# Recurrent and second products in column tiles of 32 outputs beside two expert layers

## The chip, the cores and the metric

The kernel runs on one core of one Trainium2 chip (trn2). The metric is the device time in microseconds of one execution of the whole program. The kernel before takes 599.69 us as the median of three runs (597.16 to 599.95).

## The reference

The input is x of shape (8, 128, 128): 1024 tokens of 128 numbers. Four blocks follow each other; each adds the output of a mixture of experts to x, and the input of each mixture is made by a conditioning step. Two of these conditioning steps are recurrences over the 128 time steps, with 8 sequences side by side:

```
# layer 1: a GRU, over t = 0..127, h is 8 x 128
z = sigmoid(xz[t] + h @ U_z + vz);  r = sigmoid(xr[t] + h @ U_r + vr)
hh = tanh(xh[t] + (r * h) @ U + vh);  h = (1 - z) * h + z * hh
# layer 3: an RNN
h = tanh(xw[t] + h @ Wh)
# mixtures of layers 1 and 2: 8 experts, hidden size 512, two of 8 chosen per token
y = sum over e of comb[:, e] * (gelu(x @ W1[e] + b1[e]) @ W2[e] + b2[e])
```

All 8 experts are computed for all tokens and weighted. Everything is fp32.

## The kernel before, in words

The tokens are worked on in 4 chunks of 32 time steps x 8 sequences = 256 tokens. Each chunk passes layer 0 (units "C" and "F"), layer 1 (units "A"), layer 2 (units "B") and layer 3. The list UNITS puts these units into slots, one unit to a slot; a unit of "A" or "B" is half an expert: two blocks of 128 hidden features. From slot A_START (line 57) on, the units of layers 1 and 2 take the slots, 128 in all (16 units x 4 chunks x 2 layers).

TensorE (PE) works through one written-out order (from line 1594). All its products go through `mm` (line 1596), so all matmul records carry line 1597. In each slot of layers 1 and 2 (loop at line 1918) the order is:

- `gru_gates_of`: two products of the GRU step, 128 x 128 weights gru_u against the state h, 128 x 8, plain fp32, into the banks ZR and HH;
- `project`: the up products of the slot's unit, two blocks of 128 features. Each is three products in the reduced format fp32r (`mm3`, line 1599: high x high, low x high, high x low), 256 columns each, into U;
- `gru_cand_of`: the candidate product of the GRU, gru_u against rh, 128 x 8, plain fp32, into HH;
- in the last 32 slots that hold recurrences, two RNN steps (`rnn_step`, rnn_w against h3, 128 x 8, plain fp32, into ZR) instead of the three GRU products, one before `down` and one after;
- a few small products of routing and biases in some slots (`logits`, `sums_l0`, `layer_bias`, `l2_pre`, `l2_inner`);
- `down`, which calls `down_layer` (line 1763) for the unit of two slots before: the second products, 128 x 128 weights l1_dn or l2_dn against gated (256 columns), plain fp32, into Y.

96 of the 128 GRU steps lie in slots of layers 1 and 2 (one a slot), the first 32 in layer 0's slots (loop at line 1895). Of the RNN's 128 steps 64 lie beside layers 1 and 2, and 64 inside layer 3 (`l3`, line 1940). ACT, DVE and POOL turn the products of a recurrence into the next state; PE waits for it on the semaphores gru_h, gru_rh and rnn_h.

Of the kernel before, what the change touches and what calls it, by code (L numbers as in the profile page):

```python
# [11 lines left out]
P = 128  # L12
B, T, D = 8, 128, 128
CT = 32
CHUNKS = T // CT
N = CT * B
# [5 lines left out]
Q = F // P  # L22
R = 16
DA = 64
LU = E * Q // 2
RSQRT2 = 0.5 ** 0.5

# [145 lines left out]
def at(start, n):  # L175

    return slice(start, start + n)
# [19 lines left out]
def adaln_ffn_program(nc, a, out):  # L197
    with ExitStack() as ctx:
# [23 lines left out]
        rnn_w = sb("rnn_w", [P, 2, D])  # L222
# [23 lines left out]
        h3 = sb("h3", [P, B + T * B])  # L246
# [10 lines left out]
        gated = sb("gated", [P, 4, 512])  # L257
# [3 lines left out]
        rh = sb("rh", [P, B])  # L261
# [43 lines left out]
        with ExitStack() as early:  # L305
# [12 lines left out]
            gru_u = sb("gru_u", [P, 3, D], scope=early)  # L318
# [85 lines left out]
        Y = [psum("Y0"), psum("Y1")]  # L404
        M = [psum("M0"), psum("M1")]
        ZR = psum("ZR")
# [1188 lines left out]
        def _(pe):  # L1595
            def mm(out, lhsT, rhs, start=True, stop=True, shared=False):
                return nc.tensor.matmul(out, lhsT, rhs, start=start, stop=stop, skip_group_check=shared)  # L1597

            def mm3(out, lhsT, rhs, first, last, shared=False):

                mm(out, lhsT[0], rhs[0], first, False, shared)
                mm(out, lhsT[1], rhs[0], False, False, shared)
                return mm(out, lhsT[0], rhs[1], False, last, shared)
# [76 lines left out]
                    mm(bank, pair_w[:, g * D:(g + 1) * D], sel_pair[:, :], g != 2, False, True)  # L1680
                    mm(bank, gru_w[:, g, :], x1[:, at(chunk * N, N)], False, False, True)

            def gru_gates_of(step):
                if step == 0:
                    pe.wait_ge(gru_scaled, 1)
                else:
                    pe.wait_ge(gru_h, step)
                if step == 0:
                    pe.wait_ge(pair_ready, 1)
                if step % CT == 0:  # L1690
                    pe.wait_ge(m_free, m_of("f", step // CT) + 1)
                    gru_inputs(step // CT)
                h = h_states[:, at((step - 1) % CT * B, B)]
                for g in (1, 0):
                    mm((ZR, HH)[g][:, at(step % CT * B, B)], gru_u[:, g, :], h, False, False, True).then_inc(gru_zr, 1)

            def gru_cand_of(step):
                pe.wait_ge(gru_rh, step + 1)
                mm(HH[:, at(N + step % CT * B, B)], gru_u[:, 2, :], rh[:, :], False, False, True).then_inc(gru_hh, 1)

            def rnn_inputs(c):
                if c:
# [1 line left out]
                pe.wait_ge(summed[1], c + 1)  # L1704
                mm(ZR[:, 0:N], rnn_w[:, 0, :], x3[:, at(c * N, N)], True, False, True)

            def rnn_step(step):
                if step:
                    pe.wait_ge(rnn_h, step)
                mm(ZR[:, at(step % CT * B, B)], rnn_w[:, 1, :], h3[:, at(step * B, B)], False, False, True).then_inc(rnn_pre, 1)  # L1710


            def wait_hidden(n):
# [49 lines left out]
            def down_layer(n):  # L1763

                stream, i, k = unit(n)
                j = filled_by(stream, i, k)
                cols = at(i // 2 % 2 * N if i < 12 else 0, N)
                pe.wait_ge(ga_full, made_by_act(n))
                if i in SETS:
                    pe.wait_ge(y_free, j - 1)  # L1770
                if (i, k) == (0, 0):
                    pe.wait_ge(ld_dn[stream == "B"], 32 - 16 * (stream == "B"))
                e = i // 2
                w = l2_dn[:, e, :, :] if stream == "B" else (l1_dn_first, l1_dn_last)[e // 4][:, e % 4, :, :]
                for h in range(2):
                    q = 2 * (i % 2) + h
                    last = mm(Y[j % 2][:, cols], w[:, q, :], gated[:, n % 4, at(h * N, N)], q == 0, q == Q - 1)
                if i in SET_ENDS:
                    last.then_inc(y_full, 1)

# [114 lines left out]
            for n in range(A_START):  # L1895
                for quarter in range(4):
                    gates, cand_step = beat(n, quarter)
                    if gates is not None:
                        gru_gates_of(gates)
                    if cand_step is not None:  # L1900
                        gru_cand_of(cand_step)
                    if quarter < 2:
                        project(n, (quarter,))
                    else:
                        if quarter == 2:
                            sums_l0(n)
                        down(n - 2, (quarter - 2,))
                if n == 0:
                    turn_rest()
                if n == 1:  # L1910
                    router_c()
                if n == MID_SLOT:
                    later_set_up()
                if n == MID_SLOT + 1:
                    address_set_up()
                if n == MID_SLOT + 4:
                    score_set_up()
            for n in range(A_START, SLOTS):
                rnn = rnn_steps(n)
                for step in gru_steps(n):  # L1920
                    gru_gates_of(step)
                logits(n)
                project(n)
                for step in gru_steps(n):
                    gru_cand_of(step)
                for step in rnn[:1]:
                    if step % CT == 0:
                        rnn_inputs(step // CT)
                    rnn_step(step)
                sums_l0(n)  # L1930
                layer_bias(n)
                l2_pre(n)
                down(n - 2)
                for step in rnn[1:]:
                    rnn_step(step)
                l2_inner(n)
                l3_first(n)


            def l3(c, step, route_next):  # L1940
                m0, y0 = M0_L3 + c * M_L3, Y0_L3 + c * Y_L3

                for n, (e, q) in enumerate(L3_UPS, 1):
                    if e % 2 == q == 0:
                        if c:
                            pe.wait_ge(scaled_all, (c - 1) * (E3 // 2) + len(POOL_FIRST) + e // 2 + 1)
                        else:
                            pe.wait_ge(*low_of(e // 2))
                    last = mm3(U[q // 2][:, q % 2 * N:(q % 2 + 1) * N], [w[:, e, q * P:(q + 1) * P] for w in l3_up],
                               [x[:, e, :] for x in scaled], e == q % 2 == 0, e == E3 - 1, True)  # L1950
                    if q % 2 == 1 and e == E3 - 1:
                        last.then_inc(u_full, 1)
                    if n % 3 == 0:
                        step(n // 3 - 1)
                    if n == 8 and route_next:
                        l3_scores(c + 1, m0, M[1])
                pe.wait_ge(l3_ready, 2 * c + 2)
                wait_m(m0 + 1 if route_next else m0)
                pe.wait_ge(third_ready, c + 1)
                for i in range(TILES):  # L1960
                    mm(M[0][:, i * D:(i + 1) * D], dwT_third[:, i * P:(i + 1) * P], l3_b2[:, :], True, False)
                    last = mm(M[0][:, i * D:(i + 1) * D], x3_c[:, i * P:(i + 1) * P], ident[:, :], False, True)
                last.then_inc(m_full, 1)
                n = 0
                for j, (i, e0, count) in enumerate(down_groups(c)):
                    pe.wait_ge(y_free, y0 + j - 1)
                    if c == i == 0:
                        pe.wait_ge(w2_split, e0 + count)

                    for q in range(2 * Q):  # L1970
                        hid, w = (hid3[0], (0, 1)) if q < Q else (hid3[1], (0,))
                        if j == 0 and q % 2 == 0:
                            pe.wait_ge(l3_hid_hi if q < Q else l3_hid_all, 2 * c + q % Q // 2 + 1)
                        b = q % Q
                        hid = hid[:, b // 2, (b % 2) * N + i * P:(b % 2) * N + (i + 1) * P]
                        for side in w:
                            last = mm(Y[j % 2][:, 0:count * D].rearrange("p (e d) -> p e d", e=count), hid,
                                      l3_dn[side][:, at(e0, count), b, :], q == side == 0, q == 2 * Q - 1)
                        if q == 2 * Q - 1:
                            last.then_inc(y_full, 1)  # L1980
                        if q % 2 == 1:
                            n += 1
                            if n % 3 != 0:
                                step(16 + n - n // 3 - 1)

            pe.wait_ge(w1_split, E3)
            for c in range(2):
                rnn_inputs(c + 2)
                l3(c, lambda s, c=c: rnn_step((c + 2) * CT + s), True)
            l3(2, idle, True)  # L1990
            l3(CHUNKS - 1, idle, False)

# [25 lines left out]
```

## Time and profile before

| | before |
|---|---|
| median of three runs, us | 599.69 |
| span of the profiled execution, us | 597.6 |
| PE busy, us (share) | 586.4 (98%) |
| PE weight loads busy, us (share) | 540.9 (91%) |
| DVE busy, us (share) | 336.0 (56%) |
| ACT busy, us (share) | 287.3 (48%) |
| matmul records | 4002 |
| granted TensorE clock, mean | 1.000 |

The span runs from the first to the last instruction of the profiled execution; its own time is not recorded beside the span. PE stands for the passes of TensorE, PEld for its weight loads, which overlap passes. A pass is pipelined and its end is modelled, so the duration of one record is longer than the distance from one pass to the next; prices are read from distances between starts. All instructions are counted on one core, and the times of rows are in us from the span's start.

### The profile page before, as it was taken

Reading aid. Unit: us, or ns where it says so; the run is one execution under the profiler, and the core shown is the slowest. Engines: PE = TensorE matmul, PEld = TensorE weight load, DVE = VectorE, ACT = ScalarE, POOL = GpSimd, SP = SyncE. Lnnn points to the kernel's source line nnn. Section 1 sums busy time; section 2 is a strip of 40 time slices with the busy share of each in tenths; the row PEclk is TensorE's granted clock in tenths of the full one; section 3 lists DMA queues with packets and bytes.
Section 4 is the critical chain, followed back from the end, with each engine's and each line's share of the span. In section 5 each row is a group of like instructions: output and inputs, shape, how many; then the busy total and the mean of one; then the engine's idle time right before and its main releaser. Section 6 shows DMA issues by size and latency. Waiting matters only on the chain.

```text
span 597.6 us, 11463 instructions
## 1 busy us (share of the span) xinstructions
PE 586.4 (98%) x4002; PEld 540.9 (91%) x4002; DVE 336.0 (56%) x1070; ACT 287.3 (48%) x955; POOL 137.6 (23%) x468
## 2 busy tenths in 40 slices
PE   8989999999999999999999999999999999999997
PEld 8779888899999999999999999989999899898996
DVE  3784645764554354454644555379795763775414
ACT  2466655655655455555555566666733323312210
POOL 3236233212222222222222220000211321312410
PEclk9999999999999999999999999999999999999999
DMA  9999900002001111001020021380503002002000
GB/s 251 310 318 130 79 5 1 2 2 72 1 1 32 43 36 38 1 5 68 5 69 2 0 73 69 75 141 2 177 1 107 6 6 108 4 6 106 10 0 10
DMA packets 55315, 35.45 MB, mean 59 GB/s; under 512 B 29993, under 2 KB 48985, under 8 KB 54745
## 3 DMA queue, kind: packets, MB, share of 16 engines
q1 hardware_dynamic: 52848, 33.93, 24.1%
q10 hardware_dynamic: 2408, 0.78, 0.7%
q8 instruction: 32, 0.52, 0.4%
q14 instruction: 27, 0.21, 0.1%
HBM read 34.06 MB, written 0.64 MB: 58 GB/s over the span
## 4 chain that ended last, share of the span: by engine, by line
PE 88%; DVE 7%; issue 2%; ACT 2%; POOL 1%; DVEq 0%; POOLq 0%
PE Y L1597 36%; PE U L1597 33%; PE ZR L1597 8%; PE HH L1597 8%; PE M L1597 3%; DVE acc_a L976 2%; DVE cmp_a L968 0%; ACT L816 0%; PE M L1613 0%; DVE rh L976 0%; DVE h L1077 0%; ACT cand_keep L781 0%; DVE acc_b L976 0%; DVE l_x_lo L968 0%; DVE h_gru L1060 0%
## 5 line engine op out<-in xcount | busy, mean ns | idle before, releaser
L803 ACT ACTIVATE gated<-U,b1T 128x256 f32<-128x256 f32 x256 | 106.7, 472 | 0.0
L1597 PE MATMUL U<-l_x_hi,l_up_hi 128*128 128x256 f32 x256 | 83.4, 326 | 0.0
L1060 DVE TENSOR_TENSOR_SCAN h_gru<-blend,cand_keep 128x16 f32<-128x16 f32 x128 | 25.2, 197 | 96.4 <-ACT cand_keep L781 83.5
L685 POOL TENSOR_SCALAR blend<-zr_s 128x8 f32<-128x8 f32 x128 | 26.5, 207 | 216.7 <-ACT zr_s L777 216.7
L785 ACT ACTIVATE h<-ZR,rnn_b 128x8 f32<-128x8 f32 x128 | 34.3, 268 | 78.5 <-PE ZR L1597 76.9
L1597 PE MATMUL U<-l_x_lo,l_up_hi 128*128 128x256 f32 x256 | 72.0, 281 | 0.0
L1597 PE MATMUL U<-l_x_hi,l_up_lo 128*128 128x256 f32 x256 | 71.6, 280 | 0.0
L1597 PE MATMUL Y<-gated,l_dn 128*128 128x256 f32 x256 | 69.6, 396 | 0.0
L781 ACT ACTIVATE cand_keep<-HH 128x8 f32<-128x8 f32 x128 | 22.9, 179 | 91.9 <-PE HH L1597 91.7
L1597 PE MATMUL U<-scaled_hi,l_up_hi 128*128 128x256 f32 x192 | 57.5, 299 | 0.0
L1597 PE MATMUL U<-scaled_lo,l_up_hi 128*128 128x256 f32 x192 | 54.2, 282 | 0.0
L1597 PE MATMUL U<-scaled_hi,l_up_lo 128*128 128x256 f32 x192 | 54.1, 282 | 0.0
L1597 PEld LDWEIGHTS HH<-h_gru,gru_u 128*128 128x128 f32 x256 | 46.5, 190 | 6.6 <-DVE h_gru L1060 1.0
L1597 PEld LDWEIGHTS ZR<-h,rnn_w 128*128 128x128 f32 x256 | 43.3, 189 | 6.9 <-ACT h L785 2.5
L1597 PEld LDWEIGHTS U<-l_x_hi,l_up_lo 128*128 128x128 f32 x256 | 48.7, 190 | 0.1
L1597 PEld LDWEIGHTS U<-l_x_hi,l_up_hi 128*128 128x128 f32 x256 | 48.6, 190 | 0.1
L1597 PEld LDWEIGHTS U<-l_x_lo,l_up_hi 128*128 128x128 f32 x256 | 48.1, 188 | 0.0
L976 DVE SCALAR_TENSOR_TENSOR acc_a<-Y,mix,acc_a 128x128 f32<-128x128 f32 x96 | 33.7, 351 | 24.7 <-PE Y L1597 22.0
L1597 PEld LDWEIGHTS Y<-gated,l_dn 128*128 128x128 f32 x256 | 44.0, 191 | 3.8 <-issue 0.2
L1597 PEld LDWEIGHTS HH<-rh,gru_u 128*128 128x128 f32 x256 | 39.1, 188 | 9.1 <-DVE rh L976 7.5
L1597 PE MATMUL ZR<-h_gru,gru_u 128*128 128x8 f32 x256 | 47.1, 256 | 0.0
L1597 PE MATMUL HH<-rh,gru_u 128*128 128x8 f32 x256 | 39.5, 227 | 2.0 <-DVE rh L976 1.5
(280 smaller groups left out, 1363.0 us busy)
## 6 DMA issues: line engine op xcount, KB each, us to landing
l_bc<-dw SPq DMA_DIRECT2D x4, 1536.0 KB, 6.3
stage<-L_ffn_W_dram SPq DMA_DIRECT2D x4, 768.0 KB, 15.4
w_raw<-L_ffn_W_dram SPq DMA_DIRECT2D x12, 256.0 KB, 5.5
l_bc<-dmix SPq DMA_DIRECT2D x9, 256.0 KB, 3.8
l_bc<-dmix SPq DMA_DIRECT2D x3, 768.0 KB, 5.2
l_up_raw<-L_ffn_W_dram SPq DMA_DIRECT2D x1, 2048.0 KB, 11.7
l_up_raw<-L_ffn_w_dram SPq DMA_DIRECT2D x1, 2048.0 KB, 13.4
l_weighted<-dmix SPq DMA_DIRECT2D x3, 512.0 KB, 4.7
```

The lines of the kernel that those rows point to most:

```text
L685: nc.gpsimd.tensor_scalar(z_part, zr_s[:, 0, :], 0.5, 0.5, ALU.mult, ALU.add)
L781: nc.scalar.activation(cand, HH[:, at(N + step % CT * B, B)], ACT.Tanh).then_inc(gru_cand, 1)
L785: nc.scalar.activation(h3[:, at((step + 1) * B, B)], ZR[:, at(step % CT * B, B)], ACT.Tanh, bias=rnn_b[:, 0:1]).then_inc(rnn_h, 1)
L803: last = nc.scalar.activation(gated[:, n % 4, h * N:(h + 1) * N], U[n % 2][:, h * N:(h + 1) * N], ACT.Gelu, bias=b1T[:, col:col + 1])
L976: return v.scalar_tensor_tensor(out=out, in0=in0, scalar=scalar, in1=in1, op0=op0, op1=op1)
L1060: v.tensor_tensor_scan(out=h_gru[:, at(step % CT * 2 * B, 2 * B)], data0=blend[:, :], data1=cand_keep[:, :], initial=0.0, op0=ALU.mult, op ...
L1597: return nc.tensor.matmul(out, lhsT, rhs, start=start, stop=stop, skip_group_check=shared)
```

## The change

Products that had 128 outputs (the columns of the weights, which become partitions of the result) are split into four products of 32 outputs each. They write to the partitions 0 to 31, 32 to 63, 64 to 95 and 96 to 127 of the same columns of the same bank, with the same right-hand side. This is done for the GRU and RNN steps in the slots from A_START on, and for the second products of layers 1 and 2. The GRU steps ahead of A_START and the RNN steps in layer 3 pass width 128 and remain one product. The up products remain as they are.

```diff
+TILE_M = 32
+            def thin(bank, cols, w, rhs, width=TILE_M):
+
+                for col in range(0, P, width):
+                    last = mm(bank[at(col, width), cols], w[:, at(col, width)], rhs, False, False, True)
+                return last
-            def gru_gates_of(step):
+            def gru_gates_of(step, width):
...
-                    mm((ZR, HH)[g][:, at(step % CT * B, B)], gru_u[:, g, :], h, False, False, True).then_inc(gru_zr, 1)
-
-            def gru_cand_of(step):
+                    thin((ZR, HH)[g], at(step % CT * B, B), gru_u[:, g, :], h, width).then_inc(gru_zr, 1)
+
+            def gru_cand_of(step, width):
                 pe.wait_ge(gru_rh, step + 1)
-                mm(HH[:, at(N + step % CT * B, B)], gru_u[:, 2, :], rh[:, :], False, False, True).then_inc(gru_hh, 1)
+                thin(HH, at(N + step % CT * B, B), gru_u[:, 2, :], rh[:, :], width).then_inc(gru_hh, 1)
-            def rnn_step(step):
+            def rnn_step(step, width=TILE_M):
...
-                mm(ZR[:, at(step % CT * B, B)], rnn_w[:, 1, :], h3[:, at(step * B, B)], False, False, True).then_inc(rnn_pre, 1)
+                thin(ZR, at(step % CT * B, B), rnn_w[:, 1, :], h3[:, at(step * B, B)], width).then_inc(rnn_pre, 1)
...
-                    last = mm(Y[j % 2][:, cols], w[:, q, :], gated[:, n % 4, at(h * N, N)], q == 0, q == Q - 1)
+                    for col in range(0, P, TILE_M):
+                        last = mm(Y[j % 2][at(col, TILE_M), cols], w[:, q, at(col, TILE_M)], gated[:, n % 4, at(h * N, N)],
+                                  q == 0, q == Q - 1)
...
-                        gru_gates_of(gates)
+                        gru_gates_of(gates, P)
...
-                        gru_cand_of(cand_step)
+                        gru_cand_of(cand_step, P)
...
-                    gru_gates_of(step)
+                    gru_gates_of(step, TILE_M)
...
-                    gru_cand_of(step)
+                    gru_cand_of(step, TILE_M)
...
-                l3(c, lambda s, c=c: rnn_step((c + 2) * CT + s), True)
+                l3(c, lambda s, c=c: rnn_step((c + 2) * CT + s, P), True)
```

## Rows read from the trace of the kernel before

**Rows 1.** The page: busy us, share, count; and the granted clock by slice.
```profile
PE 586.4 (98%) x4002; PEld 540.9 (91%) x4002; DVE 336.0 (56%) x1070; ACT 287.3 (48%) x955; POOL 137.6 (23%) x468
...
PEclk9999999999999999999999999999999999999999
```

**Rows 2.** Table by stretch: the stretches of GRU and of RNN beside the layers.
```profile
core 0: us, PE busy (x) PEld busy (x) DVE busy (x) ACT busy (x) POOL busy (x), PEclk, DMA share, GB/s
125.00:353.00 228.00, 227.25 (x1599) 214.36 (x1598) 114.84 (x452) 128.38 (x499) 53.64 (x282) 1.00 0.09 29
353.00:430.00 77.00, 76.41 (x519) 71.76 (x517) 49.48 (x128) 50.53 (x159) 2.08 (x9) 1.00 0.39 90
```

**Rows 3.** Chain of waits, 300 to 306 us: start, us, what.
```profile
300.40 0.86 PE Y L1597 x4
...
302.42 0.12 PE HH L1597 x2
302.54 0.97 PE Y L1597 x4
303.50 0.12 PE HH L1597 x2
303.63 0.22 PE ZR L1597 x2
303.85 0.82 PE U L1597 x6
```

**Rows 4.** Groups by line and form, PE, 115 to 437 us.
```profile
L1597 PE MATMUL Y<-gated,l_dn 128*128 128x256 f32 x256 | 69.6, 396 | 0.0
...
L1597 PE MATMUL HH<-rh,gru_u 128*128 128x8 f32 x200 | 30.1, 223 | 0.7 <-DVE rh L976 0.5
L1597 PE MATMUL HH<-h_gru,gru_u 128*128 128x8 f32 x200 | 28.5, 215 | 0.0
L1597 PE MATMUL ZR<-h,rnn_w 128*128 128x8 f32 x128 | 19.0, 221 | 0.0
```

**Rows 5.** Timeline of all engines, 302 to 304.5 us: start, us, what.
```profile
302.14 0.28 PE L1597 MATMUL U<-l_x_lo,l_up_hi 128*128 128x256 f32 x1
302.14 0.31 PEld L1597 LDWEIGHTS HH<-rh,gru_u 128*128 128x128 f32 x2
...
302.37 0.73 PEld L1597 LDWEIGHTS Y<-gated,l_dn_first 128*128 128x128 f32 x4
302.39 1.11 PE L1597 MATMUL Y<-gated,l_dn_first 128*128 128x256 f32 x4
...
302.58 0.18 ACT L781 ACTIVATE cand_keep<-HH 128x8 f32<-128x8 f32 x1 [0.76 <-PE HH L1597]
...
302.79 0.19 DVE L1060 TENSOR_TENSOR_SCAN h_gru<-blend,cand_keep 128x16 f32<-128x16 f32 x1 [0.99 <-ACT cand_keep L781]
...
303.13 0.41 PEld L1597 LDWEIGHTS HH<-h_gru,gru_u 128*128 128x128 f32 x2
```

**Rows 6.** Timeline of PE in the set-up, 24.9 to 28.5 us.
```profile
25.19 0.27 PE L1660 MATMUL M<-ident,l_v 128*128 128x128 f32 x1
25.30 0.27 PE L1661 MATMUL M<-ident,l_w_in 128*128 128x128 f32 x1
25.50 0.84 PE L1597 MATMUL M<-gru_c,cond_tok 128*40 128x384 f32 x2
...
27.78 0.43 PE L1597 MATMUL M<-ident,b_in 64*128 64x64 f32 x2
```

**Rows 7.** Timeline of the weight loads, 24.9 to 28.5 us.
```profile
25.50 0.15 PEld L1597 LDWEIGHTS M<-gru_c,cond_tok 128*40 128x40 f32 x2 [0.17 <-issue]
26.27 0.73 PEld L1597 LDWEIGHTS U<-h,l_up 128*128 128x128 f32 x4 [0.62 <-DVE silu L976]
...
28.14 0.19 PEld L1597 LDWEIGHTS M<-ident,l_u_in 36*64 36x64 f32 x2
```

**Rows 8.** Groups of weight loads by form, whole span: count, busy us, mean ns.
```profile
L1597 PEld LDWEIGHTS HH<-rh,gru_u 128*128 128x128 f32 x256 | 39.1, 188 | 9.1 <-DVE rh L976 7.5
...
L1597 PEld LDWEIGHTS M<-ident,l_u_in 36*64 36x64 f32 x2 | 0.2, 130 | 0.1
L1597 PEld LDWEIGHTS M<-gru_c,cond_tok 128*40 128x40 f32 x2 | 0.2, 114 | 0.2 <-issue 0.2
```

## The prediction

> **What bounds the kernel now.** I read the page first: TensorE is busy nearly all of the span, its weight loads too, and no other engine comes near [rows 1]. Then the table by stretch: between 125 and 430 us, where layers 1 and 2 run and where the change lies, PE is busy 303.7 of 305.0 us at granted clock 1.00 (2.4 GHz) [rows 2]. So in that stretch time is the sum of what TensorE does, and idle time of other engines is worth nothing. The chain of waits then shows one slot, the unit that repeats: a candidate product of the GRU, four passes of second products (Y), two gate products, six passes of up products (U), in all 2.25 us [rows 3]. That chain consists of PE alone.
>
> Next I ask what one product costs. A plain fp32 product shows as two pairs of a weight load and a pass: the 100 GRU steps in the window give 200 records per product, and 128 second products of layer 2 give 256 [rows 4]. Inside a slot there are two prices. Four Y passes follow each other at 0.86 / 4 = 0.216 us where nothing delays the second [rows 3]; a U pass over the same 256 columns, in fp32r, takes 0.82 / 6 = 0.14 [rows 3], so a plain fp32 pass streams them at well under that rate, and the next load hides beneath it. A recurrent product has only 8 columns, so its pass is short and the loads set the pace: the two loads of a candidate take 0.31 us together, one of them 0.19, so the second starts 0.12 after the first at 302.14, and Y's first load at 302.37 [rows 5, 8]: about 0.11 us each, 0.22 us per product.
>
> The recurrences themselves are nearly on time: after the candidate, ACT's tanh starts at 302.58 and the state's scan at 302.79, done at 302.98, while the gates load at 303.13 [rows 5]. Whatever lengthens PE's part of a slot only gives these chains more room; they are no term here.
>
> **Part 1, the second products.** There are 4 chunks x 16 units x 2 halves x 2 layers = 256 of them (256 records of layer 2 in [rows 4], and as many of layer 1 in two tiles). Each becomes four products of 32 outputs, each still over 256 columns and in two passes: 8 pairs for 2. A pass streams the same columns as before, only into a quarter of the array, so it should still take 0.216 us. What counts is how many run at once, and the trace of before has no two products on different columns, so I bound it. If all four tiles stream side by side the product keeps its 2 x 0.216 = 0.43 us. If none does, it is 8 x 0.216 = 1.73 us, +1.30. Between lies what the order of issue allows: the code issues tile 0 pass 1, tile 0 pass 2, tile 1 pass 1 and so on. Two passes of one tile use the same columns and must follow each other, as the Y passes do now [rows 3]; and every pass in this trace starts in the order in which it was issued, a load starting as the pass before it starts (the Y load of 302.37 just ahead of its pass at 302.39) [rows 5]. So tile 1's first pass can join tile 0's second, but not get ahead of it: each tile adds one pass, 4 x 0.216 = 0.86 us for a product, +0.432. I take this, as it is what the nearest rows give without any new rule: 256 x 0.432 = **+110.6 us**. Nothing hides it, since PE has no idle time there [rows 2]. If in addition each tile's first load waits for the pass before it, 4 x 0.028 us comes on top per product, 28.7 us in all.
>
> The Trainium skill (TensorE: Matmul & The Clock Gate, Part 3, "What overlaps and what doesn't") says that matmuls begin and end strictly in program order while tiles of different column groups run together, a few ns apart. No run here shows two column groups yet; by that rule the second products would cost the +110.6 us that I take, and by its packing speedups alone, with each tile's passes free of order, next to nothing.
>
> **Part 2, the recurrent products.** In the slots beside layers 1 and 2 there are 96 GRU steps with 3 products, and 64 steps of the RNN (128 records in [rows 4]): 352 products. Each goes from 2 pairs to 8. A load's length falls with its outputs: two loads of 40 outputs start within 0.15 - 0.114 = 0.036 us of each other, two of 64 within 0.19 - 0.130 = 0.06 us, against 0.11 for 128 [rows 7, 8]. By outputs, 32 cost 0.028, and 8 x 0.028 = 0.22 us: no change. By the shortest pair that the trace has, 8 x 0.036 = 0.28 us, +0.06. By the shortest pair that it has in a long run of pairs, 0.11 us, the product would take 0.88, +0.66. If loads into different columns run together it could fall below 0.22 (rival 2). I take the 40-output pair, as it is the nearest in size: 352 x 0.06 = **+21.1 us**, ends 0 and +232.
>
> **Part 3, going from one tile form to another.** The up products stay whole and stand between narrow ones, so each slot changes form twice. What that costs is in the set-up, where single narrow products stand between whole ones. Normally a load starts while the pass before it still streams. At the three changes of form it does not: the whole product at 25.30 ends at 25.57 and the 40-output load starts at 25.50; the pass ending at 26.34 is followed by a load at 26.27; the one ending at 28.21 by a load at 28.14 [rows 6, 7]. Each time the load starts 0.07 us before the modelled end. The modelled ends run past the streaming: transposes back to back start 0.11 us apart [rows 6], so the one at 25.30 has streamed by 25.41, and the load came 0.09 us later. Into narrow, a slot's last U pass ends 302.42 [rows 5], so the first load starts at 302.35, eight loads of 0.028 and Y's first of 0.028 follow, and Y streams at 302.60 instead of 302.37 + 0.11 = 302.48: +0.12. Into whole, the U load that now starts with the last gate pass waits for its end: +0.10. So 0.11 for a change of form. The count: 2 x 128 slots, and about 23 whole products inside the narrow stretches (8 biases, 4 + 4 products of layer 2's input, 3 of GRU inputs, 4 left from layer 0) with 2 each, 302 in all: **+33.2 us**. The lower end is 2 x 128 x 0.09 = 23 us; the upper, where Y's second load after the change is exposed too, 45 us.
>
> Everything else stays: GRU steps ahead of layer 1 and all of layer 3 pass width 128, which is the one product of before. Semaphores are still signalled once, by the last tile; no DMA, wait or queue moves. PE gets 12 more instructions for each of 608 products; whether it can take them at that rate is the upper end of part 2.
>
> **Sum.** Span 597.6 + 110.6 + 21.1 + 33.2 = 762.5 us. The profiled execution's time is known by this span only; the median of the runs is 599.69, 2.1 above it, and that lies outside the program's instructions and stays: **765 us**. Its own range, from parts 1 to 3: 733 (21.1 and 10 less) to 805 (28.7 and 12 more).
>
> **Rivals.** (1) *Tiles side by side without regard to the order of passes.* Then a pair of Y products costs only the loads that fill the tiles, 6 x 0.028 = 0.17 us a slot, 21.5 in all: 597.6 + 21.5 + 21.1 + 33.2 + 2.1 = 675 us, and 635 with the low ends. For it: nothing says that a blocked pass must block the next tile. Against: rows show only starts in order. (2) *Faster: weight loads of the four column tiles run together.* The eight loads of a recurrent product then need two rounds of 0.036 = 0.07 us instead of 0.22, 352 x 0.15 = 52.8 us saved, while the second products lose nothing and the changes of form cost 33.2: 580 us. It decides once a recurrent product falls under 0.22 - 33.2 / 352 = 0.126 us. Against it: it needs 16 instructions in that time, 8 ns each, where the quickest pair here takes 36 ns [rows 7]; and part 1 must be free as well. (3) *The tiling does not do what it says*: products on different columns run one after the other. 256 x 1.30 = 332 us, with parts 2 and 3: 986 us. For it: no row shows an overlap of two passes. (4) *Pairs limited in their rate* to the 0.11 us of long runs: 765 + 211 = 976 us, and beyond 986 with (3).
>
> **How the numbers follow.** Chances: my forecast 0.47, rival 1 0.21, rival 2 0.09, rivals 3 and 4 0.20 together, no visible change 0.03. Each case other than rival 2 has the changes of form, at least 23 us, so slower is 0.88, within 0.5% (what a measurement of this kernel can tell from none) 0.03, faster 0.09. Leaving out rival 2 and no change (0.12), the range reaches from the low end of rival 1 to rival 3: 630 to 990. The likeliest case alone lies within 733 to 805.
>
> **What would show it.** Part 1: in the list by line, Y passes of 32 outputs with four times the count, and in the chain eight of them about 0.86 us (0.43 by rival 1, 1.73 by rival 3). Part 2: eight loads of a recurrent product over about 0.28 us. Part 3: a load just after each change of form that starts 0.07 us before the end of the pass ahead, twice a slot. The slot grows from 2.25 to about 3.5 us, while the stretches before layer 1 and in layer 3 keep their lengths. A slot under 2.25 us would prove parts 1 and 3 both wrong.

## The result, and the profile after

The changed kernel takes 592.36 us as the median of four runs (592.10 to 592.43), the kernel before 599.69: ratio 0.989, 95% interval 0.986 to 0.991. It is faster by 1.1%, where I had forecast 765 us and a range from 630 up. The span went from 597.6 to 590.5 us.

The page of the changed kernel, busy us, share and count:

```profile
PE 576.3 (98%) x7650; PEld 472.9 (80%) x7650; DVE 336.5 (57%) x1070; ACT 280.0 (47%) x955; POOL 139.8 (24%) x468
```

PE remains the bound [rows 1], with 7650 passes for 4002, yet less busy time, and 68 us less of weight loads. The products were split as the change says; the list by line and form shows it (PE, 115 to 430 us):

```profile
L1598 PE MATMUL Y<-gated,l_dn 128*32 128x256 f32 x1024 | 67.2, 381 | 0.0
```

Second products of layer 2 have four times the records of [rows 4] and a busy time of 67.2 us where it was 69.6: busy time counts a stretch once, so four narrow passes occupy the time of one whole pass. The chain of waits says the same of a slot (296 to 304 us; start, us, what), to be held against [rows 3]:

```profile
298.08 0.91 PE U L1598 x6
...
300.08 0.05 PE HH L1598 x7
300.14 0.06 PE ZR L1598 x8
300.20 0.90 PE U L1598 x6
301.10 0.18 PE HH L1598 x8
301.28 0.88 PE Y L1598 x14
...
302.28 0.90 PE U L1598 x6
```

From U to U this is 2.12 and 2.08 us, against 2.25. The two gates fell from 0.34 to about 0.11, the candidate with Y from 1.09 to 1.06, and U rose from 0.82 to 0.90. The timelines of PE and of the loads (300.5 to 302.5 us) show why:

```profile
300.82 0.28 PE L1598 MATMUL U<-l_x_lo,l_up_hi 128*128 128x256 f32 x1
301.03 0.25 PE L1598 MATMUL HH<-rh,gru_u 128*32 128x8 f32 x8
301.11 1.07 PE L1598 MATMUL Y<-gated,l_dn_last 128*32 128x256 f32 x16
301.98 0.23 PE L1598 MATMUL HH<-h_gru,gru_u 128*32 128x8 f32 x7
...
302.06 0.22 PE L1598 MATMUL ZR<-h_gru,gru_u 128*32 128x8 f32 x7
302.21 0.38 PE L1598 MATMUL U<-l_x_hi,l_up_hi 128*128 128x256 f32 x1
```

```profile
301.03 0.16 PEld L1598 LDWEIGHTS HH<-rh,gru_u 128*32 128x32 f32 x8
301.08 0.61 PEld L1598 LDWEIGHTS Y<-gated,l_dn_last 128*32 128x32 f32 x16
...
302.03 0.16 PEld L1598 LDWEIGHTS ZR<-h_gru,gru_u 128*32 128x32 f32 x7
302.21 0.19 PEld L1598 LDWEIGHTS U<-l_x_hi,l_up_hi 128*128 128x128 f32 x1
```

Eight loads and eight passes of the candidate start between 301.03 and Y's first pass at 301.11: 0.08 us where it was 0.22. Eight loads take 0.16 us together although one alone takes about 0.11 (mean 108 ns), so their starts lie some 7 ns apart. Sixteen Y passes fit between 301.11 and the gates at 301.98: 0.87 us, as four whole ones before. At both changes of form PE stops: the U pass of 300.82 would have been followed 0.12 later, and the narrow load came at 301.03, 0.09 late; seven gate passes start some 7 ns apart from 302.06, the last at about 302.10, and the U load comes at 302.21, 0.10 to 0.11 later.

Where the gain went, counted from the start of each slot's first U pass to the next slot's: the 73 GRU slots without small products lost 10.7 us in all, the usual one 0.17 (median 2.25 before, 2.08 after). The 19 other GRU slots (with biases, routing products, inputs of the recurrence or layer 0's last units in them) took 2.6 us more; one with a bias product, whole among narrow ones, went from 2.36 to 2.51. The 32 RNN slots lost 0.2, their usual 2.02 us unchanged. The last three slots hold no recurrent product, so their narrow second products stand alone between whole ones: they took 1.1 us more (1.46 to 1.58 us each before, 1.91 or 1.92 after). That sums to 7.2 us, and the span fell by 7.1.

PE also waits longer for the GRU's state (waits of the loads, before and after: total us, times, longest):

```profile
PEld HH L1597 <- DVE rh L976: 7.5, 25, 0.7
```

```profile
PEld HH L1598 <- DVE rh L977: 14.6, 45, 0.7
PEld HH L1598 <- DVE h_gru L1061: 4.9, 21, 0.3
```

Some of this is the stop at a change of form, which the view puts down to the semaphore: DVE's rh of 302.73 was done at 302.85, and the candidate's first load came at 303.11, 0.20 after the start of the last U pass at 302.91.

### The profile page after: what moved, and what is told of

It reads as the page before. It is cut to its first block, busy times and chain, and to the rows that moved or that the text cites. A ratio compares the mean times of both kernels' runs of the same rounds, so it can differ in the third digit from the quotient of the medians.

```text
span 590.5 us, 18759 instructions
## 1 busy us (share of the span) xinstructions
PE 576.3 (98%) x7650; PEld 472.9 (80%) x7650; DVE 336.5 (57%) x1070; ACT 280.0 (47%) x955; POOL 139.8 (24%) x468
## 4 chain that ended last, share of the span: by engine, by line
PE 84%; DVE 9%; ACT 3%; issue 2%; POOL 1%; DVEq 0%; POOLq 0%
PE U L1598 34%; PE Y L1598 33%; PE HH L1598 8%; PE ZR L1598 5%; PE M L1598 4%; DVE acc_a L977 2%; DVE cmp_a L969 1%; DVE rh L977 1%; DVE x L969 1%; DVE cmp_b L969 1%; ACT cand_keep L782 0%; DVE h_gru L1061 0%; DVE l_x_lo L969 0%; ACT gated L804 0%; PE M L1620 0%
## 5 line engine op out<-in xcount | busy, mean ns | idle before, releaser
L1598 PE MATMUL U<-l_x_hi,l_up_hi 128*128 128x256 f32 x256 | 85.2, 333 | 0.0
L686 POOL TENSOR_SCALAR blend<-zr_s 128x8 f32<-128x8 f32 x128 | 27.7, 216 | 206.1 <-ACT zr_s L778 206.1
L1598 PE MATMUL Y<-gated,l_dn 128*32 128x256 f32 x1024 | 67.2, 381 | 0.0
L1598 PEld LDWEIGHTS HH<-h_gru,gru_u 128*32 128x32 f32 (+1 forms) x832 | 33.1, 115 | 20.2 <-DVE h_gru L1061 4.9
L1598 PEld LDWEIGHTS ZR<-h,rnn_w 128*32 128x32 f32 (+1 forms) x640 | 34.7, 125 | 14.6 <-ACT h L786 3.3
L1598 PEld LDWEIGHTS HH<-rh,gru_u 128*32 128x32 f32 (+1 forms) x832 | 24.8, 114 | 25.0 <-DVE rh L977 14.6
L977 DVE SCALAR_TENSOR_TENSOR rh<-zr_s,h_gru 128x8 f32<-128x8 f32 x128 | 21.1, 164 | 35.6 <-ACT zr_s L776 14.9
L1598 PE MATMUL Y<-l_dn_hi,hid_hi 128*128 128x512 f32 (+1 forms) x100 | 39.8, 400 | 0.2 <-DVE acc_a L977 0.2
L1598 PE MATMUL HH<-rh,gru_u 128*32 128x8 f32 (+1 forms) x832 | 34.7, 191 | 4.9 <-DVE rh L977 4.0
## 6 DMA issues: line engine op xcount, KB each, us to landing
stage<-L_ffn_W_dram SPq DMA_DIRECT2D x4, 768.0 KB, 16.3
```

What stands on the lines that cost most here:

```text
L686: nc.gpsimd.tensor_scalar(z_part, zr_s[:, 0, :], 0.5, 0.5, ALU.mult, ALU.add)
L977: return v.scalar_tensor_tensor(out=out, in0=in0, scalar=scalar, in1=in1, op0=op0, op1=op1)
```

## The experiments

Theory A, formed from the two traces: products in different column groups run together, whatever their order of issue, and so do their weight loads. A recurrent product becomes cheap, a second product costs what it did, and each change of form stops PE.

**One half of the change alone.** First only the recurrent products in tiles, then only the second products:

```diff
-                    for col in range(0, P, TILE_M):
-                        last = mm(Y[j % 2][at(col, TILE_M), cols], w[:, q, at(col, TILE_M)], ...
+                    last = mm(Y[j % 2][:, cols], w[:, q, :], gated[:, n % 4, at(h * N, N)], q == 0, q == Q - 1)
```

> The second products are whole again; only the recurrent products go in tiles. Theory A, from the two kinds of slot (GRU, three recurrent products: 2.25 to 2.08 us; RNN, two: 2.02 to 2.01): a recurrent product saves 0.16 us, the second products nothing, and two changes of form a slot cost 0.31. Here a slot has four changes: 96 x (0.62 - 0.48) + 32 x (0.62 - 0.32) = 23 us over the kernel before, 623 us. Rival B, in which the second products save and changes of form are nearly free: about 600 us.

```diff
-            def rnn_step(step, width=TILE_M):
+            def rnn_step(step, width=P):
-                    gru_gates_of(step, TILE_M)
+                    gru_gates_of(step, P)
-                    gru_cand_of(step, TILE_M)
+                    gru_cand_of(step, P)
```

> The recurrent products are whole again; only the second products go in tiles. Theory A: two changes of form a slot and nothing saved, 128 x 0.31 = 40 us over the kernel before, 639 us, with the four Y passes' time unchanged at 0.86 us a slot. Rival B, in which the second products save: about 592 us, as after.

Measured: 618.02 us for the recurrent products alone (ratio 1.031, 1.028 to 1.034) and 623.78 for the second ones alone (1.042, 1.038 to 1.046). Neither half gains anything by itself; both are slower than before. Chains of a slot, the first kernel and then the second:

```profile
302.22 0.18 PE HH L1598 x8
302.40 0.06 PE ZR L1598 x8
302.46 0.91 PE U L1598 x6
303.38 0.18 PE HH L1598 x8
303.55 1.06 PE Y L1598 x4
```

```profile
301.07 0.12 PE HH L1598 x2
301.19 1.00 PE Y L1598 x16
302.19 0.32 PE HH L1598 x2
302.51 0.22 PE ZR L1598 x2
302.74 0.81 PE U L1598 x6
```

With recurrent products alone each slot has four stops (HH 0.18 twice, U 0.91, Y 1.06), 2.39 us, as Theory A has it; the whole run lies 5 us under the 623 expected. With second products alone I had counted two full stops and got 15 us too many: behind the candidate, a short whole product that sets its own pace by loads, the narrow Y loses almost nothing (1.00 against 0.97 in [rows 3]); only the step from streaming Y back to whole gates costs 0.20 (0.32 against 0.12). The price of a change depends on which load it uncovers. Rival B falls: the second products save nothing.

**The gates whole again.**

```diff
-                    gru_gates_of(step, TILE_M)
+                    gru_gates_of(step, P)
```

> As after, but the two gate products of a GRU step are whole; each slot still changes form twice. Theory A: the two products give back 0.16 us each in 96 slots, 31 us, 623 us. Rival B, in which the recurrent products save nothing: 592 us.

Measured: 616.22 us (1.028, 1.024 to 1.031), 24 more than after; rival B falls here too. Its chain of a slot:

```profile
301.89 0.89 PE Y L1598 x16
302.77 0.32 PE HH L1598 x2
303.09 0.22 PE ZR L1598 x2
303.32 0.80 PE U L1598 x6
```

The usual slot grew by 0.34 us (median 2.08 to 2.42), as two products of 0.16 say. The total is below the 31 us expected: the 73 GRU slots without small products grew by 20.5 us together and the 19 others by 3.4, as slots that were longer than 2.2 us already grew little, most of them by less than 0.2.

**The order of issue.** The second products tile by tile, both halves of one tile first:

```diff
-                for h in range(2):
-                    q = 2 * (i % 2) + h
-                    for col in range(0, P, TILE_M):
+                for col in range(0, P, TILE_M):
+                    for h in range(2):
+                        q = 2 * (i % 2) + h
```

> As after, but the second products are issued tile by tile: both halves (four passes) of tile 0, then of tile 1, and so on. Theory A1, each column group takes its own passes from the queue whatever the others wait for: 592 us, a slot's Y stretch still 0.86 us. Theory A2, only passes that stand close in the order overlap and a waiting pass holds up all behind it: a tile's four passes follow each other and the next tile joins with the last of them, 13 x 0.216 = 2.8 us instead of 0.86 a slot, 592 + 128 x 1.9 = 840 us.

Measured: 593.81 us (0.991, 0.988 to 0.995); the sixteen passes fill the same stretch (timeline of PE):

```profile
297.67 1.08 PE L1598 MATMUL Y<-gated,l_dn_first 128*32 128x256 f32 x16
298.53 0.23 PE L1598 MATMUL HH<-h_gru,gru_u 128*32 128x8 f32 x6
```

0.86 us, though four passes of tile 0 stand ahead of the first of tile 1. A pass that waits for its own columns does not hold up the passes of other columns behind it.

**The same instructions on one column group.** All four pieces go to partitions 0 to 31:

```diff
-                        last = mm(Y[j % 2][at(col, TILE_M), cols], w[:, q, at(col, TILE_M)], gated[:, n % 4, at(h * N, N)],
-                                  q == 0, q == Q - 1)
+                        last = mm(Y[j % 2][at(0, TILE_M), cols], w[:, q, at(col, TILE_M)], gated[:, n % 4, at(h * N, N)],
+                                  q == col == 0, q == Q - 1 and col == P - TILE_M)
```

> As after, but the four narrow pieces of each second product all go to the partitions 0 to 31, so all their passes use the same 32 columns of the array. The sums of the other 96 partitions are left out, and those of the first 32 add up four pieces; the instructions are as many and as long as in after. Theory A, passes in different column groups run together and those in one group follow each other: the 16 passes of a slot take 16 x 0.216 = 3.46 instead of 0.86 us, 128 x 2.6 = 332 us more, 924 us. Rival F, a narrow pass is short for another reason than its column group: 592 us.

```diff
-                    last = mm(bank[at(col, width), cols], w[:, at(col, width)], rhs, False, False, True)
+                    last = mm(bank[at(0, width), cols], w[:, at(col, width)], rhs, False, False, True)
```

> As after, but the four narrow pieces of each recurrent product all go to the partitions 0 to 31 of their bank; the other 96 partitions keep the inputs' part alone, so the recurrences compute something else, with as many instructions as after. Theory A, loads of different column groups run together and loads into one group follow each other at 0.028 us (by outputs): a recurrent product costs 8 x 0.028 = 0.22 us again, 0.16 more than the 0.06 of after, 96 x 3 x 0.16 + 64 x 0.16 = 56 us more, 648 us. Rival G, a narrow load takes 7 ns wherever it goes, as the starts in the timeline of after are apart: 592 us.

Measured: 911.78 us for the second products (1.525, 1.520 to 1.531; 12 under the 924 expected) and 649.47 for the recurrent ones (1.086, 1.083 to 1.089). Rivals F and G fall. With one group the narrow passes follow each other (timeline of PE, second products):

```profile
304.07 0.39 PE L1598 MATMUL U<-l_x_hi,l_up_hi 128*128 128x256 f32 x1
...
305.06 3.40 PE L1598 MATMUL Y<-gated,l_dn_first 128*32 128x256 f32 x15
...
308.30 0.38 PE L1598 MATMUL Y<-gated,l_dn_first 128*32 128x256 f32 x1
...
308.71 0.39 PE L1598 MATMUL U<-l_x_hi,l_up_hi 128*128 128x256 f32 x1
```

From the first to the sixteenth pass 308.30 - 305.06 = 3.24 us, 0.216 each, and a slot of 4.64 us. For the recurrent products the time agrees with loads of 0.028 us one after the other, by outputs, as I had costed them in part 2; only across groups do they run together. For the recurrent products this rests on the time alone. The pieces of these two runs share the addresses of their results as well as the columns; the two were not told apart.

**Two tiles of 64 outputs.**

```diff
-TILE_M = 32
+TILE_M = 64
```

> As after, with two tiles of 64 outputs instead of four of 32. Theory A, the loads of different column groups run together and a load's length goes with its outputs (0.055 us for 64): a recurrent product costs two rounds of 0.055, about 0.05 us more than after, 96 x 0.15 + 32 x 0.1 = 18 us more, 610 us. Rival E, what is saved does not depend on the width: 592 us.

Measured: 602.66 us (1.005, 1.003 to 1.007), slower than with 32 and slightly slower than before, though 7 us under the 610 expected. Its chain:

```profile
303.21 0.07 PE HH L1598 x4
303.27 0.12 PE ZR L1598 x4
303.39 0.90 PE U L1598 x6
304.29 0.22 PE HH L1598 x4
304.51 0.91 PE Y L1598 x8
```

The recurrent parts sum to 0.41 us (0.07 + 0.12 + 0.22) against 0.29 (0.05 + 0.06 + 0.18), about 0.04 more a product, near the 0.05 expected. The stops stay the same, and the smaller saving no longer pays for them.

**The up products in one form with the rest.** In plain fp32, in tiles (high halves kept in full), and the same whole as a control:

```diff
-                        last = mm3(u, [w[:, i // 2, cols] for w in up[stream == "B"]],
-                                   [x[:, :] for x in (l1_x, l2_x)[stream == "B"]], True, True)
+                        for col in range(0, P, TILE_M):
+                            last = mm(u[at(col, TILE_M), :], up[stream == "B"][0][:, i // 2, cols][:, at(col, TILE_M)],
+                                      (l1_x, l2_x)[stream == "B"][0][:, :])
```

> As after, and each up product of layers 1 and 2 becomes one plain fp32 product in four tiles instead of three whole fp32r products (the high halves keep all bits, the low halves are still made but not used). All products of a usual slot then have one form, so no change of form is left. Theory A: an up product costs 2 x 0.216 = 0.43 instead of 3 x 0.118 = 0.35 us, 0.16 us more a slot, and the waits at the two changes of form (0.09 and 0.10 in the timeline of after) and the up products' uncovered first load (0.11) go: a GRU slot is 0.86 + 0.86 + 3 x 0.06 = 1.91 instead of 2.09 us, an RNN slot 1.85 instead of 2.02, together 22 us less, 570 us. Rival C, changes of form cost nothing and the slot is set otherwise: 592 + 128 x 0.16 = 612 us. Rival D, the state's round trip through ACT and DVE takes over as the bound of a slot: 592 us or little less, with PE waiting for rh and h_gru in most slots.

```diff
+                        last = mm(u, up[stream == "B"][0][:, i // 2, cols], (l1_x, l2_x)[stream == "B"][0][:, :])
```

> As after, and each up product of layers 1 and 2 is one whole plain fp32 product (two passes of 0.216 us) instead of three whole fp32r ones (0.118 each). Both changes of form a slot stay. Theory A: 0.156 us more a slot, so 2.24 in GRU and 2.18 in RNN slots, 592 + 128 x 0.156 = 612 us; beside it the run with the same products in tiles (585 us, RNN slots 1.85 us) has the two changes of form less, which prices them at 0.32 us of an RNN slot. Rival: the slot is set by the state's round trip and stays near 2.09 us, 592 us.

Measured: 585.17 us in tiles (0.976, 0.973 to 0.978), 605.84 whole (1.013, 1.011 to 1.016), where Theory A had 570 and 612. So the version in tiles beats both kernels, although an up product itself became dearer, and rival C falls. RNN slots, where no round trip binds, price the stops (timelines of PE, whole and then tiled):

```profile
379.58 1.13 PE L1598 MATMUL U<-l_x_hi,l_up_hi 128*128 128x256 f32 x4
380.64 0.25 PE L1598 MATMUL ZR<-h,rnn_w 128*32 128x8 f32 x8
...
381.75 1.13 PE L1598 MATMUL U<-l_x_hi,l_up_hi 128*128 128x256 f32 x4
```

```profile
372.62 1.05 PE L1598 MATMUL U<-l_x_hi,l_up_hi 128*32 128x256 f32 x16
...
373.55 1.05 PE L1598 MATMUL Y<-gated,l_dn_last 128*32 128x256 f32 x16
...
374.48 1.05 PE L1598 MATMUL U<-l_x_hi,l_up_hi 128*32 128x256 f32 x16
```

2.17 against 1.86 us: 0.31 for both changes of form, near the 0.32 expected. In GRU slots most of that is not collected, as rival D has it: the shortest take 1.92 us, but those without small products average 2.10 instead of 1.91 (2.15 in after), and the 585 us lie 15 over Theory A's 570. The waits show the reason:

```profile
PEld HH L1598 <- DVE rh L977: 32.9, 75, 1.5
```

PE now waits 75 times for the round trip of the GRU's state, where it was 45 times in after, with no stop at a change of form left in a usual slot to account for it. So A holds for what PE does, and D for the GRU slots. The trace shows part of what makes the trip long: of the 91 GRU slots in which the candidate's load idles for over 0.08 us (31.5 us in all), 55 (22.5 us) have DVE still in another instruction when ACT has finished the sigmoid. At 296.03 us, for example, DVE begins an operation of 0.69 us that prepares weights of layer 3, the sigmoid of 296.12 takes 0.18, rh starts only at 296.64, and the load at 296.85. What the slots would take without such operations was not tried.

**Layer 0 in tiles as well**, on top of that version: its up, second and recurrent products go through a helper that makes four tiles.

```diff
+            def tiled(out, lhsT, rhs, start=True, stop=True):
+                for col in range(0, P, TILE_M):
+                    last = mm(out[at(col, TILE_M), :], lhsT[:, at(col, TILE_M)], rhs, start, stop)
+                return last
...
-                        gru_gates_of(gates, P)
+                        gru_gates_of(gates, TILE_M)
```

> As the run with tiled up products, and the up, second and recurrent products of layer 0 go in tiles too. Theory A: the 32 GRU steps there save about 0.12 us for each of 3 products, 11 us, and the other products keep their time, so about 10 us less than that run. Rival: layer 0 waits for loads from memory and for other engines, and nothing is won, or the instruction stream, four times as dense there, holds PE up and the run is slower.

Measured: 587.14 us (0.980, 0.978 to 0.982), nothing won over 585.17. The waits for rh grew from 32.9 us to:

```profile
PEld HH L1598 <- DVE rh L977: 47.7, 91, 3.0
```

Of the 14.8 us more, 11.4 lie before 127 us, where layer 0 is worked on (4.9 us there before this edit, 16.3 with it). So the rival holds: what PE saves there it waits.

## Why the prediction was wrong

**Part 1 failed, and with it the forecast.** I wrote that "tile 1's first pass can join tile 0's second, but not get ahead of it", from rows in which all passes use the same columns. Order in one queue and one resource is no evidence of order across resources. The term was +110.6 us and measured about zero: 0.87 us a slot of sixteen passes, in the order of after and tile by tile alike, and 0.216 us a pass as soon as all use one group. The Trainium skill's rule that I quoted (TensorE: Matmul & The Clock Gate, Part 3, "What overlaps and what doesn't") has two halves: that tiles run together agrees with the 0.87 us; that matmuls start strictly in program order does not agree with the 0.86 us of tile by tile, nor with the timeline of the tiled up products shown below, and here the measurement decides.

**Part 2 had the wrong sign.** The price of one narrow load, 0.028 us by outputs, stands: the one-group run took 649.47 us where 648 follows from it. That eight of them add up does not. I took +0.06 a product, +21.1 us in all; measured, a product falls by 0.16, from 0.22 to about 0.06 (gates 0.05 and 0.06 in the chain; three products less a pair of changes at 0.31 make the 0.17 of a usual GRU slot, two make the RNN slots' nothing), which is 56 us saved. The bound "16 instructions in 0.126 us" that I held against rival 2 was no bound: the candidate's 16 take 0.08 us.

**Part 3 was right in mechanism and short in size.** The two stops were forecast at 0.12 + 0.10 and read 0.09 + 0.10. But a pair of changes costs 0.31 us where nothing else binds (2.17 against 1.86 above; 0.32 or more in the three slots without recurrent products), not 0.22. What I left out is the up products' first load, 0.11: it stays whole and uncovered behind the narrow gates. I had read 0.82 / 6 = 0.14 us for a U pass [rows 3] and so not seen that load in it; starts of U passes lie 0.12 apart from the second on. A change is also dear only where it uncovers something, as the second products alone showed.

With these two prices my own counts give, as an estimate, 599.7 - 352 x 0.16 + 151 x 0.31 = 590.2 us (352 products, and 302 changes as 151 pairs), against 592.36 measured.

**The rivals.** Rival 2, the faster one with 0.09, had the mechanism: loads of four groups together, second products free. Its 0.15 saved a product is near the 0.16 measured; its 580 us come out too fast because it took my 33.2 us for the changes of form, where 151 pairs at 0.31 cost 47. Rival 1, tiles without regard to order, was right on part 1 but carried my part 2 with it, and so came out at 675 (its low end is 597.6 + 2.1 + 21.5 + 23 = 644, not the 635 that I wrote). Rivals 3 and 4 fall with the rows of after: sixteen Y passes in 0.87 us, eight pairs of the candidate in 0.08. My last sign, that a slot under 2.25 us would prove parts 1 and 3 both wrong, was itself wrong: the slot came to 2.08, and it was parts 1 and 2.

## What to carry to other kernels

Here a whole product with 8 columns was paid by its two weight loads (0.22 us), and its four tiles of 32 outputs loaded at the same time (about 0.06): price the load, not the pass. The saving pays only if narrow products stand together: each change between whole and narrow stopped TensorE for 0.09 or 0.10 us and could uncover a load (0.31 us a pair), so either half of this change alone was slower than none, and giving the up products the same form was worth more than their dearer arithmetic. Bound an operation that the trace does not show by rows that share its resource: in the rows that I used all passes went to the same columns, so they could not tell the order of a queue from the order of one group of columns.

## What the hardware showed that I had not expected

In these traces the column groups run each at its own pace. In the kernel with tiled up products one group can be ahead of the others (timeline; start, us, what):

```profile
297.93 0.19 PE L1598 MATMUL ZR<-h_gru,gru_u 128*32 128x8 f32 x4
...
297.96 0.38 PE L1598 MATMUL U<-l_x_hi,l_up_hi 128*32 128x256 f32 x1
...
297.97 0.19 PE L1598 MATMUL ZR<-h_gru,gru_u 128*32 128x8 f32 x3
298.00 1.04 PE L1598 MATMUL U<-l_x_hi,l_up_hi 128*32 128x256 f32 x15
```

A pass of U starts at 297.96, ahead of three ZR passes that were issued before it, and the other U passes follow from 298.00. And starts of narrow loads and passes lie some 7 ns apart when they go to different groups: sixteen of the candidate's instructions in 0.08 us, where a load and a pass of a whole recurrent product took 0.11 [rows 5].
